# GINE's gathers add to edge rows already in their buffer; VectorE's addition of edge rows is gone

## The chip, the cores and the metric

One core of a Trainium2 chip runs the whole program. The metric is the device time of that core in microseconds, the median over runs of the same program. "Profile" is one execution taken by the hardware profiler; its times are us from the start of its span. PE is TensorE, DVE is VectorE, ACT is ScalarE, POOL is GpSimd, SP is the engine whose queue issues the plain DMAs.

## What is computed

Four graph layers in a row over 50000 nodes with 128 features and 12500 edges sorted by destination: GCN (L0), GAT (L1), a message passing net with four rounds (L2), and GINE (L3), each followed by a residual and a layer norm. The change lies in GINE:

```python
def _L3_gnn_ref(h, edge_index, edge_attr, eps, W1, g1, b1, W2, g2, b2):
    ...
    msg = jax.nn.relu(h[src] + edge_attr)
    aggr = jax.ops.segment_sum(msg, dst, num_segments=n)
    z = (1.0 + eps) * h + aggr
    z = jax.nn.relu(_batchnorm(z @ W1, g1, b1))
    z = z @ W2
    z = jax.nn.relu(_batchnorm(z, g2, b2))
    return z + h
```

All in float32. The edge part, `h[src] + edge_attr`, relu and the sum by destination, is what this document follows.

## The kernel before

Edges have slots in order of destination. A group is 512 slots, four times 128 partitions, so `EG` = 25 groups cover the edges; nodes without edges go through a dense chain (`NG` = 98 groups of up to 512 nodes) that runs beside all the edge phases. The phases gcn, gat, mpn and gine follow each other, as each gathers rows that the one before has stored.

The order of all this work is not written by hand. `add` (line 850) registers each step with its engine, an estimated duration, a rank, the steps that it comes after, and the PSUM banks that it fills or empties; `timetable` (line 54) plays the steps through once, gives each engine the ready step of least rank, and so fixes one list for each engine and the bank of each step. Engines then run their lists in order, and wait on semaphores for what is not done.

GINE's steps for group k are, with the buffer u = k mod 6 (`UM` = 6):

- `load` (SP): three DMAs of 256 KB, the group's own rows of `x3_table` into `mD[u]`, the row `keep_row` broadcast into `mK[u]`, and the edge attributes from `attr_slots` into `mX[u]` (lines 1305 to 1307). Each adds to the semaphore `edge_in`. From group 6 on SP waits for z of group k - 6.
- `gath` (POOL): four indirect DMAs (line 1158), each 128 rows of 512 bytes from `x3_table` by the index of the source node into a quarter of `mG[u]`, semaphore `edge_gathered`. From group 6 on POOL waits until T of group k - 6 has filled its bank.
- `edge` (DVE): mG = mG + mX, 128x512. It waits for gather and load; in the first six groups it also writes the ones beside `mT[u]`.
- `relu` (ACT, line 1774), `T` (PE, four transposes, line 719), `sum` (DVE, a scan along the slots, line 1803), `back` (PE, four transposes, line 725), `zrow` (DVE, line 1795), `z` (ACT, four activations, line 1782), `gram` (PE, four matmuls, line 1601), `store` (SP, line 1310).

POOL also has one step of the dense chain, `gain` (line 1361): it adds a row of constants to the normed rows, once ScalarE's `norm2` is done. The trace calls all the edge buffers `arena`, the table `x3_table` it calls `x_table`. When all z are stored, the block ends and the batch norm's moments are made from the gram matrix.

Of the kernel before, what the change touches and what calls it, by code (L numbers as in the profile page):

```python
# [113 lines left out]
def build(nc, a, out):  # L114
# [20 lines left out]
    with ctx:  # L135
# [518 lines left out]
        def nm(t):  # L654

            return t[:, 0:GC].rearrange("p (j d) -> p j d", j=4)
# [150 lines left out]
        def slot_rows(t, k, half=0):  # L807

            return t[bass.ds(k * GC + half * EP, GC), :].rearrange("(j p) d -> p j d", j=4)
# [40 lines left out]
        def add(key, engine, us, rank, *after, lag=0.0, fills=0, empties=()):  # L850

            work[key] = (engine, us, lag, rank, fills, empties, after)
# [180 lines left out]
        for k in range(EG):  # L1033
            n_, rank, U_ = "gine", GE + EG + ME + k, UM
            whole = [("mpn", "store", e_) for e_ in range(ME - EG, ME)]
            add((n_, "load", k), "SP", 1.2, rank, (n_, "z", k - U_), *(whole if k < U_ else [("mpn", "store", ME - EG + k)]), lag=2.5)
            add((n_, "gath", k), "POOL", 5.0, rank, (n_, "T", k - U_), *whole, lag=2.0)
            add((n_, "edge", k), "DVE", 0.7, rank, (n_, "gath", k), (n_, "load", k))
            add((n_, "relu", k), "ACT", 0.6, rank, (n_, "edge", k))
            add((n_, "T", k), "PE", 0.45, rank, (n_, "relu", k), fills=1)  # L1040
            add((n_, "sum", k), "DVE", 1.4, rank, (n_, "T", k), (n_, "sum", k - 1), (n_, "back", k - U_), empties=["T"])
            add((n_, "back", k), "PE", 0.45, rank, (n_, "sum", k), fills=1)
            add((n_, "zrow", k), "DVE", 0.7, rank, (n_, "back", k), empties=["back"])
            add((n_, "z", k), "ACT", 1.7, rank, (n_, "zrow", k), (n_, "gram", k - U_), (n_, "store", k - U_))
            add((n_, "gram", k), "PE", 0.95, rank, (n_, "z", k))
            add((n_, "store", k), "SP", 0.4, rank, (n_, "z", k), lag=2.5)
# [31 lines left out]
        with ExitStack() as main:  # L1078
# [10 lines left out]
            def wide(t):  # L1089
                return t[:, 0:GC]  # L1090
# [57 lines left out]
            def normalised(act, n, L, u, P, J, rows_, to):  # L1148

                _, _, _, rstd, shift = norm_small(L, u, P, J)  # L1150
                act.wait_ge(S("shifts"), n)
                for j in range(J):
                    ins = nc.scalar.activation(to[0:P, j, :], rows_[0:P, j, :], ACTF.Identity, bias=shift[:, j:j + 1],  # L1153
                                               scale=rstd[:, j:j + 1])
                ins.then_inc(S("normed"), 1)

            def row_gather(frm, to, index):
                return nc.gpsimd.indirect_dma_start(out=to, out_offset=None, in_=frm,  # L1158
                                                    in_offset=bass.IndirectOffsetOnAxis(ap=index, axis=0))
# [26 lines left out]
            with nc.Block() as block:  # L1186
                @block.sync
                def _(sp):
# [107 lines left out]
                    def gine(step, k):  # L1296
                        u = k % UM
                        if step == "load":
                            if k < UM:
                                sp.wait_ge(S("attr_in"), 16)  # L1300
                                edge_stored_all(sp, "mpn", ME - EG, EG)
                            else:
                                sp.wait_ge(S("normed"), turn["gine", "z", k - UM])
                                sp.wait_ge(S(f"edge_stored{slot['mpn', ME - EG + k]}"), stored_n["mpn", ME - EG + k])
                            sp.dma_start(nm(mD[u]), slot_rows(x3_table, k)).then_inc(S(f"edge_in{u}"), 16)
                            sp.dma_start(wide(mK[u]), keep_cols(k)).then_inc(S(f"edge_in{u}"), 16)
                            sp.dma_start(nm(mX[u]), slot_rows(attr_slots, k)).then_inc(S(f"edge_in{u}"), 16)
                        else:
                            sp.wait_ge(S("normed"), turn["gine", "z", k])
                            sp.dma_start(slot_rows(z_slots, k), with_one(mT[u])[:, :, 0:D]).then_inc(S(f"edge_stored{u}"), 16)  # L1310
# [9 lines left out]
                def _(pool):  # L1320
# [105 lines left out]
                    def gine(step, k):  # L1426
                        u = k % UM
                        if k == 0:
                            edge_stored_all(pool, "mpn", ME - EG, EG)
                        if k >= UM:  # L1430
                            b, n = bank["gine", "T", k - UM][0]
                            pool.wait_ge(S(f"filled{b}"), n)
                        tick(pool)
                        for j in range(4):
                            row_gather(x3_table, nm(mG[u])[:, j, :], idx[:, 4 * k + j:4 * k + j + 1]).then_inc(S(f"edge_gathered{u}"), 16)

                    stages = {"dense": dense, "src": src, "place": place, "fetch": fetch, "once": once, "gcn": gcn, "gat": gat, "mpn": mpn,
                              "gine": gine}
# [182 lines left out]
                def _(act):  # L1621
# [148 lines left out]
                    def gine(step, k):  # L1770
                        u = k % UM
                        if step == "relu":
                            act.wait_ge(S("edge_rows"), k + 1)
                            nc.scalar.activation(wide(mG[u]), wide(mG[u]), ACTF.Relu).then_inc(S("edge_relu"), 1)
                        else:
                            b, n = bank["gine", "back", k][0]
                            act.wait_ge(S(f"drained{b}"), n)
                            if k >= UM:
                                act.wait_ge(S("gram_added"), turn["gine", "gram", k - UM])
                                act.wait_ge(S(f"edge_stored{u}"), stored_n["gine", k - UM])  # L1780
                            for j in range(4):
                                ins = nc.scalar.activation(with_one(mT[u])[:, j, 0:D], nm(mD[u])[:, j, :], ACTF.Copy,
                                                           scale=last[:, 4 * k + j:4 * k + j + 1])
                            ins.then_inc(S("normed"), 1)
# [6 lines left out]
                def _(dve):  # L1791
# [207 lines left out]

                    def gine(step, k):  # L2000
                        u = k % UM
                        if step == "edge":
                            dve.wait_ge(S(f"edge_gathered{u}"), gathered_n["gine", k])
                            dve.wait_ge(S(f"edge_in{u}"), loaded_n["gine", k])
                            if k < UM:
                                nc.vector.memset(with_one(mT[u])[:, :, D:D + 1], 1.0)
                            tt(wide(mG[u]), wide(mG[u]), wide(mX[u]), ALU.add).then_inc(S("edge_rows"), 1)
                        elif step == "sum":
                            b, n = bank["gine", "T", k][0]
                            dve.wait_ge(S(f"filled{b}"), n)  # L2010
                            if k:
                                dve.wait_ge(S(f"drained{bank['gine', 'T', k - 1][0][0]}"), bank["gine", "T", k - 1][0][1])
                            if k >= UM:
# [371 lines left out]
```

## Time and profile before

| | us |
|---|---|
| median of 3 runs | 3889.31 |
| lowest and highest | 3882.12, 3897.0 |
| the profiled execution | 3890.96 |
| its span, first to last instruction | 3889.3 |

| engine | busy us | share of the span | instructions |
|---|---|---|---|
| PE | 2845.4 | 73% | 14557 |
| DVE | 2373.7 | 61% | 7905 |
| ACT | 2478.8 | 64% | 5332 |
| POOL | 1921.1 | 49% | 1984 |

The shares are means over phases with different limits. What the change is worth is read from GINE's edge phase, which lies between 2741.93 us (its first load) and 2899.32 us (its last z). A window gives busy times in a stretch, a timeline the instructions in order of time with the idle time ahead of each and who ended it.

### The profile page before, as it was taken

To read this page: it belongs to the slowest core of one execution; us is meant where nothing else is said; L and a number is where in the kernel's file an instruction comes from. 1 tells how busy PE (TensorE), PEld (TensorE's weight loads), DVE (VectorE), ACT (ScalarE), POOL (GpSimd) and SP (SyncE) were. 2 spreads that over 40 slices of the span, in tenths; PEclk is the share of its full clock that TensorE was granted. 3 is DMA by queue.
4 is the path that set the end of the run, shared out by engine and by line. 5 is a ranking of instruction groups with operands and counts; after the bars stand their busy time and mean duration, and the time that the engine had idled before them with its cause. 6 is when DMAs were issued, how large, how long until landed. Compare 5 with 4: busy or idle time off the path is not lost. (4 is left out here: it accounts for less than half of the span.)

```text
span 3889.3 us, 54783 instructions
## 1 busy us (share of the span) xinstructions
PE 2845.4 (73%) x14557; PEld 2003.8 (52%) x14557; DVE 2373.7 (61%) x7905; ACT 2478.8 (64%) x5332; POOL 1921.1 (49%) x1984
## 2 busy tenths in 40 slices
PE   0476977988876877878889999977759999943310
PEld 0254755666755555555566667655544444423210
DVE  2653544578889777778777787778741111168741
ACT  0375878876654756656577777777726566679831
POOL 0387777366765654545266768670640000034476
PEclk9998988999986989888899999998969999965555
DMA  3222277476767212222156666663663343479740
GB/s 97 67 44 71 80 230 208 142 200 194 224 182 204 76 52 62 65 60 57 41 170 189 186 177 200 175 179 103 198 171 121 124 129 129 133 255 309 264 141 31
DMA packets 656286, 558.07 MB, mean 143 GB/s; under 512 B 60613, under 2 KB 525123, under 8 KB 655887
## 3 DMA queue, kind: packets, MB, share of 16 engines
q1 hardware_dynamic: 608034, 471.09, 39.9%
q0 software_dynamic: 48000, 84.01, 8.2%
q8 instruction: 110, 1.80, 0.2%
q14 instruction: 142, 1.16, 0.1%
HBM read 341.34 MB, written 221.49 MB: 145 GB/s over the span
## 5 line engine op out<-in xcount | busy, mean ns | idle before, releaser
L1158 POOL DMA_INDIRECT arena<-mpn_table,idx x400 | 433.7, 1084 | 148.5 <-issue 117.4
L1153 ACT ACTIVATE dense_x<-dense_rows,dense_shift,dense_rstd 128x128 f32<-128x128 f32 x1176 | 478.7, 484 | 21.5 <-DVE dense_shift L1146 20.9
L719 PE MATMUL bank<-ident,arena 128*128 128x128 f32 x1700 | 274.0, 300 | 219.7 <-DMA arena<-in_x,src_i 37.7
L719 PEld LDWEIGHTS bank<-ident,arena 128*128 128x128 f32 x1700 | 215.7, 155 | 299.7 <-issue 187.6
L2206 DVE BATCH_NORM_STATS2 ystat<-t 128x512 f32 (+2 forms) x123 | 85.2, 693 | 421.5 <-ACT t L2196 421.5
L1158 POOL DMA_INDIRECT arena<-gcn_table,idx x300 | 286.9, 956 | 106.2 <-issue 93.5
L725 PE MATMUL bank<-ident,t 128*128 128x128 f32 x492 | 118.8, 423 | 287.4 <-ACT t L2328 287.3
L1798 DVE TENSOR_TENSOR arena<-arena 128x512 f32<-128x512 f32 x350 | 268.6, 775 | 91.6 <-ACT arena L1632 72.1
L1626 ACT COPY arena<-bank 128x512 f32<-128x512 f32 x375 | 211.2, 581 | 171.1 <-PE bank L719 98.5
L1803 DVE TENSOR_TENSOR_SCAN arena<-arena 128x512 f32<-128x512 f32 x192 | 253.9, 1322 | 53.5 <-ACT arena L1730 33.8
L784 ACT ACTIVATE O<-t,shift,rstd 128x128 f32<-128x128 f32 x492 | 200.1, 480 | 121.8 <-POOL shift L771 121.7
L744 PE MATMUL bank<-t,V 128*128 128x512 f32 (+1 forms) x592 | 268.5, 600 | 7.3 <-ACT t L2187 7.2
L731 PE MATMUL bank<-bias,ones_bf 128*128 128x512 bf16 x519 | 207.6, 400 | 83.6 <-ACT arena L1626 22.5
L1123 DVE BATCH_NORM_STATS2 dense_st<-dense_rows 128x6 f32<-128x128 f32 x1176 | 256.5, 281 | 10.1
L2223 POOL TENSOR_TENSOR small<-small 128x1 f32<-128x1 f32 x1 | 0.6, 556 | 516.3 <-DVE small L2253 516.3
L725 PEld LDWEIGHTS bank<-ident,t 128*128 128x128 f32 x492 | 95.3, 220 | 311.0 <-ACT t L2328 174.3
L1626 ACT COPY dense_cols<-bank 128x512 f32<-128x512 f32 (+1 forms) x294 | 168.4, 580 | 83.8 <-PE bank L719 81.4
L1361 POOL TENSOR_TENSOR dense_hidden<-dense_x,c_all 128x512 f32<-128x512 f32 x98 | 120.8, 1234 | 203.6 <-ACT dense_x L1153 202.6
L744 PE MATMUL bank<-dense_cols,Wg 128*128 128x512 f32 x392 | 201.1, 621 | 20.5 <-ACT dense_cols L1626 14.6
L1798 DVE TENSOR_TENSOR arena<-arena,bank 128x512 f32<-128x512 f32 x225 | 148.3, 678 | 83.1 <-PE bank L736 80.5
L767 POOL TENSOR_TENSOR rstd<-vpe,neg_half 128x4 f32<-128x4 f32 x123 | 124.5, 1012 | 146.1 <-DVE vpe L761 146.0
L1632 ACT ACTIVATE dense_hidden<-bank,cb 128x512 f32<-128x512 f32 x196 | 133.1, 683 | 71.1 <-PE bank L744 69.7
(268 smaller groups left out, 7958.1 us busy)
## 6 DMA issues: line engine op xcount, KB each, us to landing
arena<-keep_row SPq DMA_DIRECT2D x225, 256.0 KB, 4.7
mpn_table<-arena SPq DMA_DIRECT2D x150, 256.0 KB, 3.4
gcn_table<-arena SPq DMA_DIRECT2D x125, 256.0 KB, 2.9
y_cols<-t SPq DMA_DIRECT2D x122, 256.0 KB, 2.1
t<-y_cols SPq DMA_DIRECT2D x122, 256.0 KB, 4.2
arena<-mpn_table SPq DMA_DIRECT2D x100, 256.0 KB, 3.2
dense_rows<-in_x SPq DMA_DIRECT2D x97, 256.0 KB, 3.3
x_nodes<-dense_x SPq DMA_DIRECT2D x97, 256.0 KB, 3.7
```

The source lines that it names most:

```text
L719: ins = nc.tensor.transpose(bank[:, j * P:(j + 1) * P], src[0:P, j, :], ident[0:P, 0:P])
L725: ins = nc.tensor.transpose(bank[0:P, j * D:(j + 1) * D], cols[:, j * P:(j + 1) * P], ident[:, :])
L731: nc.tensor.matmul(bank[0:P, 0:J * D].rearrange("p (j d) -> p j d", j=J), ones_bf[:, 0:P], bias3[:, row, :].unsqueeze(1).to_broadcast([128 ...
L744: ins = nc.tensor.matmul(bank[:, 0:C], w, cols[:, 0:C], start=(i == 0), stop=(i == len(parts) - 1))
L784: ins = nc.scalar.activation(dst[0:P, j, :], src[0:P, j, :], ACTF.Identity, bias=shift[u][0:P, j:j + 1], scale=rstd[u][0:P, j:j + 1])
L1123: ins = nc.vector.bn_stats(st[:, j, :], rows_[0:P, j, :])
L1153: ins = nc.scalar.activation(to[0:P, j, :], rows_[0:P, j, :], ACTF.Identity, bias=shift[:, j:j + 1], scale=rstd[:, j:j + 1])
L1158: return nc.gpsimd.indirect_dma_start(out=to, out_offset=None, in_=frm, in_offset=bass.IndirectOffsetOnAxis(ap=index, axis=0))
L1626: nc.scalar.copy(to, psum[b][:, 0:to.shape[1]]).then_inc(S(f"drained{b}"), 1)
L1632: nc.scalar.activation(to, psum[b][:, 0:to.shape[1]], ACTF.Relu, bias=bias).then_inc(S(f"drained{b}"), 1)
L1798: return nc.vector.tensor_tensor(out_, in0, in1, op)
L1803: return nc.vector.tensor_tensor_scan(summed(to), d0, d1, start, op0, op1)
```

## The change

The edge attributes are loaded straight into `mG[u]`, where the gathered rows go. POOL's gathers get `compute_op=ALU.add`: each of the four indirect DMAs adds the row that it fetches to what lies in the buffer. The step `edge` on VectorE is gone, and ScalarE's `relu` waits for the gathers themselves. POOL no longer waits for T of group k - 6 but for load k, which comes after z of group k - 6. The ones beside `mT[u]` are written by `sum`, which also waits for the load now. `mX` isn't used by GINE any more.

```diff
-            add((n_, "gath", k), "POOL", 5.0, rank, (n_, "T", k - U_), *whole, lag=2.0)
-            add((n_, "edge", k), "DVE", 0.7, rank, (n_, "gath", k), (n_, "load", k))
-            add((n_, "relu", k), "ACT", 0.6, rank, (n_, "edge", k))
+            add((n_, "gath", k), "POOL", 5.0, rank, (n_, "load", k), *whole, lag=2.0)
+            add((n_, "relu", k), "ACT", 0.6, rank, (n_, "gath", k))
...
+            def row_add(frm, to, index):
+                return nc.gpsimd.indirect_dma_start(out=to, out_offset=None, in_=frm, compute_op=ALU.add,
+                                                    in_offset=bass.IndirectOffsetOnAxis(ap=index, axis=0))
...
-                            sp.dma_start(nm(mX[u]), slot_rows(attr_slots, k)).then_inc(S(f"edge_in{u}"), 16)
+                            sp.dma_start(nm(mG[u]), slot_rows(attr_slots, k)).then_inc(S(f"edge_in{u}"), 16)
...
-                        if k >= UM:
-                            b, n = bank["gine", "T", k - UM][0]
-                            pool.wait_ge(S(f"filled{b}"), n)
+                        pool.wait_ge(S(f"edge_in{u}"), loaded_n["gine", k])
                         tick(pool)
                         for j in range(4):
-                            row_gather(x3_table, nm(mG[u])[:, j, :], idx[:, 4 * k + j:4 * k + j + 1]).then_inc(S(f"edge_gathered{u}"), 16)
+                            row_add(x3_table, nm(mG[u])[:, j, :], idx[:, 4 * k + j:4 * k + j + 1]).then_inc(S(f"edge_gathered{u}"), 16)
...
-                            act.wait_ge(S("edge_rows"), k + 1)
+                            act.wait_ge(S(f"edge_gathered{u}"), gathered_n["gine", k])
...
-                        if step == "edge":
-                            dve.wait_ge(S(f"edge_gathered{u}"), gathered_n["gine", k])
+                        if step == "sum":
+                            b, n = bank["gine", "T", k][0]
+                            dve.wait_ge(S(f"filled{b}"), n)
                             dve.wait_ge(S(f"edge_in{u}"), loaded_n["gine", k])
                             if k < UM:
                                 nc.vector.memset(with_one(mT[u])[:, :, D:D + 1], 1.0)
-                            tt(wide(mG[u]), wide(mG[u]), wide(mX[u]), ALU.add).then_inc(S("edge_rows"), 1)
```

As the steps changed, the timetable gives other orders from GINE's start on. POOL's row of GINE gathers (four DMAs a group) and dense additions, first before, then after:

```order
381 L1158 DMA arena<-x_table,idx 128x128 x4
382 L1361 TENSOR_TENSOR dense_hidden<-dense_x,c_all 128x512
383 L1158 DMA arena<-x_table,idx 128x128 x8
384 L1361 TENSOR_TENSOR dense_hidden<-dense_x,c_all 128x512
385 L1158 DMA arena<-x_table,idx 128x128 x4
386 L1361 TENSOR_TENSOR dense_hidden<-dense_x,c_all 128x512
387 L1158 DMA arena<-x_table,idx 128x128 x16
388 L1361 TENSOR_TENSOR dense_hidden<-dense_x,c_all 128x512
389 L1158 DMA arena<-x_table,idx 128x128 x12
390 L1361 TENSOR_TENSOR dense_hidden<-dense_x,c_all 128x512
391 L1158 DMA arena<-x_table,idx 128x128 x12
392 L1361 TENSOR_TENSOR dense_hidden<-dense_x,c_all 84x512
```

```order
381 L1157 DMA arena<-x_table,idx 128x128 x4
382 L1364 TENSOR_TENSOR dense_hidden<-dense_x,c_all 128x512 x2
383 L1157 DMA arena<-x_table,idx 128x128 x12
384 L1364 TENSOR_TENSOR dense_hidden<-dense_x,c_all 128x512
385 L1157 DMA arena<-x_table,idx 128x128 x8
386 L1364 TENSOR_TENSOR dense_hidden<-dense_x,c_all 128x512
387 L1157 DMA arena<-x_table,idx 128x128 x12
388 L1364 TENSOR_TENSOR dense_hidden<-dense_x,c_all 128x512
389 L1157 DMA arena<-x_table,idx 128x128 x12
390 L1364 TENSOR_TENSOR dense_hidden<-dense_x,c_all 84x512
391 L1157 DMA arena<-x_table,idx 128x128 x52
```

The last dense addition moved from behind gather 13 to ahead of gather 12.

TensorE's row for groups 13 to 18, behind the last matmuls of the dense chain (L719 is T, L725 back, L1601 or L1602 gram; four instructions a step), first before, then after:

```order
3184 L719 MATMUL bank<-ident,arena 128x128 x8
3185 L725 MATMUL bank<-ident,arena 128x128 x8
3186 L1601 MATMUL bank<-arena 128x129 x8
3187 L719 MATMUL bank<-ident,arena 128x128 x8
3188 L725 MATMUL bank<-ident,arena 128x128 x8
3189 L1601 MATMUL bank<-arena 128x129 x8
3190 L719 MATMUL bank<-ident,arena 128x128 x4
3191 L725 MATMUL bank<-ident,arena 128x128 x4
3192 L719 MATMUL bank<-ident,arena 128x128 x4
3193 L1601 MATMUL bank<-arena 128x129 x4
3194 L725 MATMUL bank<-ident,arena 128x128 x4
3195 L1601 MATMUL bank<-arena 128x129 x4
```

```order
3183 L719 MATMUL bank<-ident,arena 128x128 x4
3184 L725 MATMUL bank<-ident,arena 128x128 x4
3185 L719 MATMUL bank<-ident,arena 128x128 x4
3186 L1602 MATMUL bank<-arena 128x129 x4
3187 L725 MATMUL bank<-ident,arena 128x128 x4
3188 L1602 MATMUL bank<-arena 128x129 x4
```

Before, the pairs 13-14 and 15-16 stood T, T, back, back, gram, gram, and the four pairs from 17 on T, back, T, gram, back, gram; now all six pairs from 13 on stand in the second way.

On VectorE each `sum` was followed by an addition of edge rows (L1798) for the next group; before and after:

```order
3301 L1798 TENSOR_TENSOR arena<-arena 128x512
3302 L1803 SCALAR_TENSOR_TENSOR arena<-arena,bank 128x512
3303 L1798 TENSOR_TENSOR arena<-arena 128x512
3304 L1795 SCALAR_TENSOR_TENSOR arena<-arena,eps,bank 128x512
3305 L1803 SCALAR_TENSOR_TENSOR arena<-arena,bank 128x512
3306 L1795 SCALAR_TENSOR_TENSOR arena<-arena,eps,bank 128x512
```

```order
3287 L1804 SCALAR_TENSOR_TENSOR arena<-arena,bank 128x512
3288 L1796 SCALAR_TENSOR_TENSOR arena<-arena,eps,bank 128x512
3289 L1804 SCALAR_TENSOR_TENSOR arena<-arena,bank 128x512
3290 L1796 SCALAR_TENSOR_TENSOR arena<-arena,eps,bank 128x512
```

Only sum and zrow are left there, in turn.

## Rows read from the trace of the kernel before

**Rows 1.** Windows: length, busy us by engine (instructions), PEclk, DMA share, GB/s.

```profile
2750.00:2875.00 125.00, 89.28 (x533) 75.86 (x533) 81.90 (x200) 69.25 (x186) 94.89 (x96) 0.82 0.87 249
2875.00:2900.00 25.00, 14.48 (x69) 11.88 (x70) 9.88 (x11) 8.07 (x23) 4.07 (x4) 0.66 0.22 56
```

**Rows 2.** Groups on POOL, 2735 to 2905: count, busy us, mean ns, idle.

```profile
L1158 POOL DMA_INDIRECT arena<-x_table,idx x100 | 98.0, 980 | 53.5 <-issue 29.0 <-DMA x_table<-arena 24.2 <-PE bank L719 0.3
L1361 POOL TENSOR_TENSOR dense_hidden<-dense_x,c_all 128x512 f32<-128x512 f32 x5 | 5.9, 1188 | 3.1 <-ACT dense_x L1153 3.1
L1361 POOL TENSOR_TENSOR dense_hidden<-dense_x,c_all 84x512 f32<-84x512 f32 x1 | 1.2, 1181 | 0.0
```

**Rows 3.** POOL in order of time: start, us, instruction, idle before.

```profile
2742.43 0.97 POOL L1158 DMA_INDIRECT arena<-x_table,idx  x1 [24.17 <-DMA x_table<-arena]
...
2789.39 1.18 POOL L1361 TENSOR_TENSOR dense_hidden<-dense_x,c_all 128x512 f32<-128x512 f32 x1 [3.06 <-ACT dense_x L1153]
...
2838.74 0.95 POOL L1158 DMA_INDIRECT arena<-x_table,idx  x1 [0.30 <-issue]
...
2878.80 1.23 POOL L1158 DMA_INDIRECT arena<-x_table,idx  x1 [0.30 <-issue]
```

**Rows 4.** SP's queue in time: loads of group 0, store 18, load 24.

```profile
2741.93 0.36 SPq L1305 DMA_DIRECT2D arena<-x_table  x1
...
2742.89 0.43 SPq L1307 DMA_DIRECT2D arena<-attr_slots  x1
...
2863.40 0.38 SPq L1310 DMA_DIRECT2D z_slots<-arena  x1
...
2864.96 0.49 SPq L1307 DMA_DIRECT2D arena<-attr_slots  x1
```

**Rows 5.** VectorE's group of edge additions, 2735 to 2905 us.

```profile
L1798 DVE TENSOR_TENSOR arena<-arena 128x512 f32<-128x512 f32 x25 | 20.5, 820 | 12.7 <-DMA arena<-x_table,idx 9.0 <-issue 3.7
```

**Rows 6.** All engines in order of time: groups 21 and 22, next T.

```profile
2878.54 0.67 DVE L1798 TENSOR_TENSOR arena<-arena 128x512 f32<-128x512 f32 x1
...
2880.22 1.28 ACT L1782 ACTIVATE arena<-arena,last 128x128 f32<-128x128 f32 x4 [0.34 <-DVE arena L1795]
...
2881.55 2.09 PE L1601 MATMUL bank<-arena 128*128 128x129 f32 x8 [0.90 <-ACT arena L1782]
...
2884.53 0.75 DVE L1795 SCALAR_TENSOR_TENSOR arena<-arena,eps,bank 128x512 f32<-128x512 f32 x1 [2.56 <-PE bank L725]
...
2885.31 1.28 ACT L1782 ACTIVATE arena<-arena,last 128x128 f32<-128x128 f32 x4 [3.81 <-DVE arena L1795]
...
2886.64 2.09 PE L1601 MATMUL bank<-arena 128*128 128x129 f32 x8 [2.15 <-ACT arena L1782]
...
2888.52 1.06 PE L719 MATMUL bank<-ident,arena 128*128 128x128 f32 x4
```

**Rows 7.** ScalarE in order of time: z of 13-14, 15-16, 24.

```profile
2839.37 2.44 ACT L1782 ACTIVATE arena<-arena,last 128x128 f32<-128x128 f32 x8 [3.97 <-DVE arena L1795]
...
2848.73 2.44 ACT L1782 ACTIVATE arena<-arena,last 128x128 f32<-128x128 f32 x8 [3.21 <-DVE arena L1795]
...
2898.04 1.28 ACT L1782 ACTIVATE arena<-arena,last 128x128 f32<-128x128 f32 x4 [3.81 <-DVE arena L1795]
```

**Rows 8.** VectorE in order of time: additions of groups 9 and 16.

```profile
2805.10 2.29 DVE L1798 TENSOR_TENSOR arena<-arena 128x512 f32<-128x512 f32 x1 [2.72 <-DMA arena<-x_table,idx]
...
2844.16 0.69 DVE L1798 TENSOR_TENSOR arena<-arena 128x512 f32<-128x512 f32 x1 [3.29 <-DMA arena<-x_table,idx]
```

**Rows 9.** DMA, 2735 to 2905 us: POOL's queue, and median us to landing.

```profile
q0 software_dynamic: 3200, 6.56, 14.1%
...
arena<-attr_slots SPq DMA_DIRECT2D x25, 256.0 KB, 6.3
```

**Rows 10.** Groups on POOL over the whole span.

```profile
L1158 POOL DMA_INDIRECT arena<-mpn_table,idx x400 | 433.7, 1084 | 148.5 <-issue 117.4 <-DMA mpn_table<-arena 29.3 <-PE bank L744 1.1
...
L1323 POOL DMA_INDIRECT node_slot<-slot_f,dst_s x100 | 97.8, 978 | 29.1 <-issue 29.1
```

More of the change, by code:

```diff
@@ L2006, in gine @@
                                 nc.vector.memset(with_one(mT[u])[:, :, D:D + 1], 1.0)
-                            tt(wide(mG[u]), wide(mG[u]), wide(mX[u]), ALU.add).then_inc(S("edge_rows"), 1)
-                        elif step == "sum":
-                            b, n = bank["gine", "T", k][0]
-                            dve.wait_ge(S(f"filled{b}"), n)
                             if k:
```

## The prediction

> **What bounds the kernel now.** GINE's edge phase is a stage of its own inside a long span, so I read it by windows first: between 2750 and 2875 us POOL is busy 94.89 of 125 us, VectorE 81.90, ScalarE 69.25, and the 16 DMA engines 0.87 [rows 1]. No engine is full by busy time, so the next view is POOL's own groups: 100 gathers of 980 ns with 29.0 us of issue gaps, that is 1.27 us apiece and 5.08 us per group of four, and six additions of dense rows [rows 2]. In order of time POOL goes without a pause from 2742.43, but for 3.06 us before a dense addition, to 2880.03 (2878.80 + 1.23) [rows 3]. So POOL sets the pace of the stage's middle. It doesn't set its end: the last z runs to 2899.32 (2898.04 + 1.28), 19.3 us after POOL is done [rows 7], while the gather of group 16 is answered 4.47 us after its last issue (2839.69 to 2844.16) [rows 3, 8]. The timeline of that tail is the view that decides. In a pair of groups z of the first (2880.22) releases gram (2881.55), which the back transposes of the second stand behind on TensorE; zrow follows (2884.53), z (2885.31), gram (2886.64), and only then TensorE comes to the next pair's T (2888.52) [rows 6]. Four such pairs run from 2851.17 (2848.73 + 2.44) to 2899.32: 12.04 us a pair, against POOL's 10.2 [rows 7, 2]. TensorE's granted clock there is 0.66, a mean between its two levels of 1.2 and 2.4 GHz; gram's eight matmuls take 2.09 us and a transposing group 1.06 [rows 1, 6].
>
> **What the addition costs now.** It is 25 TENSOR_TENSORs, 820 ns mean, 20.5 us in all, with 12.7 us of idle ahead of them, 9.0 of it for gathers that haven't landed [rows 5]. That idle is no gain: ScalarE's relu will wait for the same landing. In the tail the add of 2878.54 stands between sum and zrow of its neighbour group, yet it ends (2879.21) before z's chain moves on, and the next T waits for gram, not for it [rows 6]. I cost its removal at nothing in the tail, 0.7 us at the first groups' latency.
>
> **Term 1, the start.** Gather 0 now starts beside load 0: SP issues its first row at 2741.93, the edge rows at 2742.89, and POOL starts at 2742.43 [rows 3, 4]. After the change it adds to rows that must be there. Edge rows land 6.3 us (median) after issue [rows 9]: 2742.89 + 6.3 = 2749.2, so POOL's stream starts 6.8 us late. Between 2742 and 2750 nothing else of POOL is on a path that ends the stage; the dense additions queued behind gather 0 belong to a chain that ends well ahead of the tail.
>
> **Term 2, POOL's queue to group 12.** In the new order all six dense additions (POOL) stand ahead of gather 12, where five stood. Thirteen groups at 5.08 are 66.0 us, six additions of 1.19 with their gap of 0.15 are 8.0, and I keep the 3.06 us of waiting [rows 2, 3]. That puts the end of gather 12 at 2749.2 + 77.1 = 2826.3. The last addition now waits for a norm that stands on ScalarE behind the relu of group 10, which itself waits for gather 10 to land; that costs between 0 and 6 us (a landing of 4.5 less what POOL has queued, up to a landing and a norm), and I take 3: 2829.3. Landing 4.5 and the way from an edge row to z 7.0 (2844.16 to 2851.17), less the add's 0.7: z of group 12 ends at 2840.1 [rows 7, 8].
>
> **Term 3, the tail.** TensorE's new order has six pairs (groups 13 to 24) of the slow pattern, T, back, T, gram, back, gram, where four stood; the two pairs ahead had two Ts and two backs together. Of those the trace shows one at 9.4 us (2841.81 to 2851.17) [rows 7]. Six pairs at 12.04 are 72.2: the stage ends at 2912.3 instead of 2899.3, so +13.0 us before anything is charged for the adding itself. Bounds: 11.5 a pair, the mean with the 9.4 pair in it (57.5/5), and no wait in term 2, give +7; 12.7 (the last pair, 2886.59 to 2899.32, rows 6 and 7) and the full 6 give +20.
>
> **Term 4, adding in the DMA.** No row of before shows an accumulating DMA. On POOL a plain gather takes 980 ns here and 1084 in the MPN stage [rows 2, 10]; the low bound is a gain of 0.03 us each (950 ns undisturbed [rows 3], when VectorE's adds no longer run beside it), the high bound a second set of descriptors, +0.98 us each. I take +0.1, nearest to what one indirect DMA differs from another here: 52 DMAs up to group 12, +5.2 us; behind that the pairs' 12.04 hides it until a group of four costs over 6.0. Landing: software packets take 14.1% of 16 engines over 170 us, 383 us of engine time for 3200 packets, 0.12 us each [rows 9]. Doubling them adds under 0.3 us a DMA; I take +1 us of landing with the read of the destination, felt twice through in-order ScalarE: +2. And the engines are already 0.87 busy [rows 1], so loads land somewhat later: +2. Sum of term 4: +9, between -3 and +100.
>
> On the read side the trace has 6.56 MB of gathered bytes at 14.1% of the engines [rows 9]. The Trainium skill, Collectives: The Full Stack, "The bandwidth ceiling: the fold count and why AG ≠ RS ≠ AR", says that an add in the DMA needs two source reads, both on the same ring, so that the operation ran at half a copy's rate. By it the gathers' share would double, 24 us more engine time against 16 us free in rows 1's window (0.13 x 125), and 8 us would show in place of my 2: the sum would be 6 us higher.
>
> **Sum.** 13.0 + 9 = +22 us on the profiled execution's 3890.96: 3912.9. The median of the runs shown is 1.65 us lower, which gives 3911. About 19.4 us (0.5%) is what a measurement of this kernel can tell from no change, so the forecast lies just over that line.
>
> **Rivals.**
> - The adding is dear on POOL. Price: at +0.5 us a DMA a group costs 7.1 us, over the pairs' 6.0, so POOL bounds to the end: 2749.2 + 25 x 7.1 + 8.0 + 3.1 + 4.5 + 1 + 6.3 = 2949.6, or +50: 3939; with descriptors doubled (+0.98), +98: 3987. It decides the tail from +0.23 us a DMA. For it: nothing in the trace bounds that cost. Against: a scatter of 4-byte elements takes 978 ns on POOL and a gather of 512-byte rows 980 [rows 2, 10], so kinds differ little there. 20%.
> - The removed add was in the way after all, and the time is not slower. Price: if the pairs go at POOL's 10.2 once VectorE has no add between sum and zrow, gathers bound to the end: 2749.2 + 127 + 8.0 + 3.1 + 4.5 + 6.3 = 2898.1, 1 us less than now; with 0.03 us less per gather, -4: 3885 to 3889. It decides if less than about 2 us of the 12.04 stand on gram and z. For it: the add took 2.29 us instead of 0.69 at 2805.10, beside a POOL addition [rows 8], and 12.7 us of idle stand ahead of it. Against: rows 6. 20%.
> - The load loop closes. A load now needs z of six groups before, and a gather needs the load: 1.6 us of issue (2863.40 store to 2864.96), 6.3 landing, 5.1 gather, up to 19.3 to z, 32.3 us in all for six groups, 5.4 a group [rows 4, 9, 7]. That is under 6.0, so it doesn't bind; with landings 8 us later it is 40.3, or 6.7 a group, and 18 groups x 0.7 are +13 on top of the forecast: 3924. 5%.
>
> About the second rival a page agrees with the 2.29 us: the Trainium skill, SBUF — State Buffer, "Who interferes with whom", has a VectorE instruction with two SBUF inputs contend with a GpSimd instruction that reads SBUF. By it the change gives back 25 x 0.13 = 3.3 us at most (820 against 690 ns), which would stand only where the add is on the path.
>
> **Chances.** Forecast 55%, dear adding 20%, not slower 20%, loop 5%. Range: the forecast's own is 3896 to 3925; the second rival takes it down to 3892 with half its weight, the first up to 3952. Over +19.4 us: a little over half of the forecast's (0.30) and all of the first and last (0.25), 0.55; within: the rest, 0.42; faster needs more than the second rival gives, 0.03.
>
> **What would show it.** VectorE 25 instructions fewer. First gather about 2749 (on before's time axis), six pairs at 12 us from group 13 on, POOL's gather at 1.05 to 1.1 us. A gather over 1.25 us speaks for the first rival, pairs at 10 us for the second, POOL idle until edge rows or z's loads land for the third. If the stage's length, from the first load to the last z, isn't some 22 us more than 157.4, the sum is wrong.

## The result: slower by 54.9 us, and where the time went

The changed kernel takes 3940.64 us (median of 4 runs, 3935.39 to 3944.51), beside 3885.72 us for the kernel before in the same session (4 runs, 3877.3 to 3897.0). The ratio is 1.0139, with a 95% interval of 1.0108 to 1.0170 (by the ratio +54.0 us, by the two medians +54.9). The forecast was 3911, +22 us: the sign was right and the size wrong.

I read the profile after in the same order as the one before. First the windows, beside [rows 1], with one more for the stage's tail:

```profile
2750.00:2875.00 125.00, 73.37 (x437) 61.05 (x436) 55.03 (x167) 58.30 (x156) 105.30 (x70) 0.82 0.79 184
2875.00:2900.00 25.00, 12.59 (x60) 10.00 (x60) 7.30 (x7) 5.90 (x16) 21.04 (x14) 0.71 0.86 192
2875.00:2950.00 75.00, 39.62 (x170) 32.08 (x171) 21.50 (x21) 18.70 (x51) 57.41 (x37) 0.59 0.66 135
```

POOL is busier (105.30 against 94.89 us of 125) and has fewer instructions done (70 against 96). Every other engine does less work in the same stretch, and the DMA engines are at 0.79 in place of 0.87. From 2875 to 2900 us, where POOL had 4.07 us of work left before, it is now 84% busy. So POOL now has work to the end of the stage. Its groups, beside [rows 2]:

```profile
L1157 POOL DMA_INDIRECT arena<-x_table,idx x100 | 155.6, 1556 | 61.0 <-DMA arena<-attr_slots 32.4 <-issue 28.5
L1364 POOL TENSOR_TENSOR dense_hidden<-dense_x,c_all 128x512 f32<-128x512 f32 x5 | 8.3, 1784 | 0.0
L1364 POOL TENSOR_TENSOR dense_hidden<-dense_x,c_all 84x512 f32<-84x512 f32 x1 | 1.2, 1177 | 0.0
```

An adding gather takes 1556 ns where a copying one took 980: 0.576 us more, 57.6 us for a hundred. The issue gaps are the same (28.5 and 29.0 us). The 32.4 us of waiting for data are nearly all the stage's start (31.52 in the rows below); after it no gap ahead of a gather is longer than the usual 0.30 us. POOL in order of time, beside [rows 3], and SP's first loads, beside [rows 4]:

```profile
2744.62 0.36 SPq L1308 DMA_DIRECT2D arena<-x_table  x1
2745.04 0.49 SPq L1309 DMA_DIRECT2D arena<-keep_row  x1
2745.58 0.43 SPq L1310 DMA_DIRECT2D arena<-attr_slots  x1
```

```profile
2751.19 1.60 POOL L1157 DMA_INDIRECT arena<-x_table,idx  x1 [31.52 <-DMA arena<-attr_slots]
...
2756.82 1.55 POOL L1157 DMA_INDIRECT arena<-x_table,idx  x1 [0.30 <-DMA arena<-attr_slots]
2757.80 2.90 POOL L1364 TENSOR_TENSOR dense_hidden<-dense_x,c_all 128x512 f32<-128x512 f32 x2
2760.86 1.55 POOL L1157 DMA_INDIRECT arena<-x_table,idx  x1 [0.16 <-issue]
...
2941.82 1.55 POOL L1157 DMA_INDIRECT arena<-x_table,idx  x1 [0.30 <-issue]
```

The first gather starts 6.57 us after the first load was issued, where it was 0.50 before (2741.93 to 2742.43). From there POOL issues without a pause to 2943.37 (2941.82 + 1.55): 192.2 us, against 137.6 before (2742.43 to 2880.03). The tail, beside [rows 6, 7]:

```profile
2879.10 1.28 ACT L1783 ACTIVATE arena<-arena,last 128x128 f32<-128x128 f32 x4 [3.81 <-DVE arena L1796]
...
2946.01 0.63 ACT L1775 ACTIVATE arena<-arena 128x512 f32<-128x512 f32 x1 [7.75 <-DMA arena<-x_table,idx]
2946.55 1.26 ACT L1783 ACTIVATE arena<-arena,last 128x128 f32<-128x128 f32 x4
...
2951.49 1.28 ACT L1783 ACTIVATE arena<-arena,last 128x128 f32<-128x128 f32 x4 [3.68 <-DVE arena L1796]
```

The relu of group 24 waits 7.75 us for its gather, and the last z ends at 2952.77 (2951.49 + 1.28), only 9.4 us after POOL is done, where 19.3 us were left before. From the z of group 14 (2879.10) to that of group 24 (2951.49) five pairs go by, 14.5 us each in the mean, close to POOL's two groups of 7.44; TensorE's 12.04 us are no longer what sets them.

| part of the stage | before | after | difference |
|---|---|---|---|
| first load to first gather | 0.50 | 6.57 | +6.1 |
| first gather to last gather's end | 137.6 | 192.2 | +54.6 |
| last gather's end to last z's end | 19.3 | 9.4 | -9.9 |
| stage, first load to last z's end | 157.4 | 208.2 | +50.8 |
| first load's place in the span | 2741.93 | 2744.62 | +2.7 |

The two last lines make +53.5 us, which is what the spans differ by (3942.8 and 3889.3). The last line is not the change's doing: over all the profiles of this document the first load lies anywhere from 2733.6 to 2756.7 us, in kernels that are the same up to there, and from the last z to the end of the span it is 989 to 991 us in each. So a stage's length tells more of a kernel than the span of one execution. The 54.6 in the middle is the 57.6 of the gathers less the 3.06 us pause before a dense addition [rows 3], which is gone.

POOL's own DMA queue, 2735 to 2960 us, beside [rows 9]:

```profile
q0 software_dynamic: 14400, 6.56, 24.3%
```

These are the same 6.56 MB, in 144 packets a gather where there were 32, and in 0.243 x 16 x 225 = 875 us of engine time where there were 383.

### The profile page after: what moved, and what is told of

It reads as the page before. It is cut to its first block and busy times, and to the rows that moved or that the text cites. A ratio compares the mean times of both kernels' runs of the same rounds, so it can differ in the third digit from the quotient of the medians.

```text
span 3942.8 us, 54754 instructions
## 1 busy us (share of the span) xinstructions
PE 2851.4 (72%) x14557; PEld 2003.9 (51%) x14557; DVE 2350.4 (60%) x7880; ACT 2474.8 (63%) x5332; POOL 1969.3 (50%) x1984
## 3 DMA queue, kind: packets, MB, share of 16 engines
q14 instruction: 141, 1.16, 0.1%
## 5 line engine op out<-in xcount | busy, mean ns | idle before, releaser
L719 PE MATMUL bank<-ident,arena 128*128 128x128 f32 x1700 | 273.0, 299 | 261.9 <-ACT arena L1775 54.9
L719 PEld LDWEIGHTS bank<-ident,arena 128*128 128x128 f32 x1700 | 213.3, 153 | 345.5 <-issue 236.8
L725 PE MATMUL bank<-ident,t 128*128 128x128 f32 x492 | 118.8, 423 | 288.1 <-ACT t L2326 285.6
L1799 DVE TENSOR_TENSOR arena<-arena 128x512 f32<-128x512 f32 x325 | 243.8, 758 | 84.1 <-ACT arena L1633 77.4
L725 PEld LDWEIGHTS bank<-ident,t 128*128 128x128 f32 x492 | 95.3, 220 | 311.7 <-ACT t L2326 174.7
L1157 POOL DMA_INDIRECT arena<-x_table,idx x100 | 155.6, 1556 | 61.0 <-DMA arena<-attr_slots 32.4
```

Source lines behind the costliest of these rows:

```text
L719: ins = nc.tensor.transpose(bank[:, j * P:(j + 1) * P], src[0:P, j, :], ident[0:P, 0:P])
L725: ins = nc.tensor.transpose(bank[0:P, j * D:(j + 1) * D], cols[:, j * P:(j + 1) * P], ident[:, :])
L1799: return nc.vector.tensor_tensor(out_, in0, in1, op)
```

## The experiments

My theory after the result: the time went to POOL, 0.58 us for each adding DMA, and terms 1 to 3 stand as forecast beneath it. The rivals: the new order of the engines' work does most of it, or the doubled load on the DMA engines does, or the wait for loads. Ratios are to the kernel before, run beside the kernel in question; its median was 3893.38 us beside the first four kernels below, 3892.48 beside the next four and 3887.28 beside the last two. A difference in us is that median times the ratio less one, with its 95% interval in brackets; the two medians differ by up to 2 us more or less. A stage's length is from one profile each.

### The changed kernel without the adding

```diff
-                            row_add(x3_table, nm(mG[u])[:, j, :], idx[...])...
+                            row_gather(x3_table, nm(mG[u])[:, j, :], idx[...])...
```

> The changed kernel with its new waits and new order, but the gathers copy and don't add (so the edge attributes are left out of the result). Theory A (the adding is dear on POOL, 0.6 us more for each of 100 gathers): POOL's gathers fall back to about 0.95 us and the stage from the first load to the last z from 208 us to between 160 and 170; the time is 5 to 13 us over the kernel before. Theory B (the new wait for the load and the new order cost it): the time stays over +40 us, though a gather takes 0.95 us again.

Measured: 3907.34 us, ratio 1.0032 (1.0020 to 1.0043), +12.5 us (7.8 to 16.7). POOL's group, and ScalarE's z of groups 12, 14, 20, 22 and 24:

```profile
L1161 POOL DMA_INDIRECT arena<-x_table,idx x100 | 94.6, 946 | 61.6 <-DMA arena<-attr_slots 34.0 <-issue 27.3
```

```profile
2843.21 1.28 ACT L1783 ACTIVATE arena<-arena,last 128x128 f32<-128x128 f32 x4 [2.65 <-DVE arena L1796]
...
2852.92 1.27 ACT L1783 ACTIVATE arena<-arena,last 128x128 f32<-128x128 f32 x4 [2.47 <-DVE arena L1796]
...
2889.95 1.28 ACT L1783 ACTIVATE arena<-arena,last 128x128 f32<-128x128 f32 x4 [3.81 <-DVE arena L1796]
...
2901.46 1.28 ACT L1783 ACTIVATE arena<-arena,last 128x128 f32<-128x128 f32 x4 [3.82 <-DVE arena L1796]
...
2913.74 1.28 ACT L1783 ACTIVATE arena<-arena,last 128x128 f32<-128x128 f32 x4 [3.81 <-DVE arena L1796]
```

This kernel has all that terms 1 to 3 speak of, and nothing of term 4. In time it costs what they add up to, 13.0; its stage in the profile is 166.7 us, 9.3 longer than before. From group 14's z (2852.92) to group 24's (2913.74) five pairs go by, 12.16 us each, where the forecast had 12.04; the pair ahead of them (2843.21 to 2852.92) took 9.7. With the adding taken away some 42 of the 54.9 us are gone.

### The kernel before, with the wait for the load alone

```diff
+                        pool.wait_ge(S(f"edge_in{u}"), loaded_n["gine", k])
                         tick(pool)
                         for j in range(4):
                             row_gather(x3_table...
```

> The kernel before with one wait more: POOL's gather of group k also waits until load k has landed; VectorE still adds and the order is the old one. Both theories: the first gather starts some 6 us after the first load's issue instead of 0.5 us. Theory A: nothing else waits, +3 to +8 us. Theory B: the load loop closes, POOL stands idle in the middle of the stage too, over +20 us.

Measured: 3898.43 us, ratio 1.0018 (1.0009 to 1.0028), +7.0 us (3.5 to 10.9). The first gather starts 7.3 us after the first load (2741.48 to 2748.82), which is term 1's wait of 6.8 beyond the old 0.5. The time agrees with it, and would agree with half of it too: in this profile the stage is 3.3 us longer (160.7), as the pause before a dense addition was 1.5 us in place of 3.1 and the tail 3.2 us shorter. Later POOL has one gap of 1.50 us in its gathers; the load loop doesn't close.

### Half of the gathers add

```diff
-                            row_add(x3_table...
+                            (row_add if j < 2 else row_gather)(x3_table...
```

> The changed kernel, but only the first two of a group's four gathers add, the other two copy (half of the edge attributes are left out). Theory A: 50 gathers of 1.55 and 50 of 0.95 us, 6.3 us a group, so POOL still bounds and the stage ends about 27 us before that of the changed kernel: +22 to +30 us against before. A rival by which the cost lies in the DMA engines or in landings would not show in POOL's durations, and would leave more than half of the loss.

Measured: 3921.33 us, ratio 1.0077 (1.0059 to 1.0094), +30 us (23 to 37). POOL's two groups:

```profile
L1157 POOL DMA_INDIRECT arena<-x_table,idx x50 | 78.1, 1562 | 46.6 <-DMA arena<-attr_slots 32.7 <-issue 13.6
L1161 POOL DMA_INDIRECT arena<-x_table,idx x50 | 49.3, 986 | 15.2 <-issue 15.2
```

Both kinds stand in one stretch, at the same load on every engine, and only the adding ones are long. Half the dose lies between +12.5 and +54.9: the first fifty cost 17.5 us over no adding, the second fifty 25 more. The first are cheaper since a part of them falls into the time that the tail had in hand. POOL's stream, from the first gather to the end of the last, is 136.8 us without adding, 165.6 here and 192.2 in the changed kernel; from its end to the last z it is 23.1, 10.8 and 9.4 us. So the first fifty lengthen the stream by 28.8 us and the tail gives 12.3 back; the second fifty lengthen it by 26.6 and get 1.4 back.

### The kernel before, with POOL kept busy before each gather

```diff
                         for j in range(4):
+                            nc.gpsimd.memset(fill[:, :], 0.0).then_inc(S("fills"), 1)
+                            pool.wait_ge(S("fills"), S.at("fills", 4 * k + j + 1))
                             row_gather(x3_table...
```

`fill` is a tile of 1 x 512.

> The kernel before (gathers copy, VectorE adds) with one small memset on POOL ahead of each of GINE's 100 gathers, whose price x the trace will show (0.3 to 0.8 us with its own handoff). No DMA is added and no wait on a load. Theory A: the stage grows by 100x less the 10 to 13 us that the tail had in hand, so with x = 0.6 the time is +45 to +50 us, like the change. A rival that puts the loss on DMA engines, landing or waits expects much less.

Measured: 3927.45 us, ratio 1.0092 (1.0077 to 1.0108), +36 us (30 to 42).

```profile
L1159 POOL DMA_INDIRECT arena<-x_table,idx x100 | 96.8, 968 | 28.4 <-POOL fill L1436 26.8 <-issue 1.6
L1436 POOL MEMSET fill<- 1x512 f32 x100 | 51.4, 514 | 25.0 <-DMA x_table<-arena 24.9
```

Half a microsecond on POOL per gather, with no adding, no new order, no wait for loads, and no change of the DMA traffic, costs most of what the change costs. So POOL's time alone is enough for a loss of this size. POOL's stream in this kernel is 182.8 us long (2750.19 to 2932.99), 45.2 more than before, and the last z ends 11.2 us behind it in place of 19.3, so the stage is 37 us longer. The +45 to +50 that I expected were for 0.6 us a gather; it came out as 0.45. The last gather and the last z:

```profile
2932.04 0.95 POOL L1159 DMA_INDIRECT arena<-x_table,idx  x1 [0.27 <-POOL fill L1436]
```

```profile
2942.93 1.28 ACT L1785 ACTIVATE arena<-arena,last 128x128 f32<-128x128 f32 x4 [3.81 <-DVE arena L1798]
```

### Fewer rows per gather: copying and adding

```diff
-                            row_gather(x3_table, nm(mG[u])[:, j, :], idx[:, 4 * k + j:4 * k + j + 1])...
+                            row_gather(x3_table, nm(mG[u])[0:64, j, :], idx[0:64, 4 * k + j:4 * k + j + 1])...
```

> The kernel before, but each of GINE's gathers fetches 64 rows (partitions 0 to 63) instead of 128; the upper half of the source rows is left out. Only POOL's duration of a gather matters here (0.95 us with 128 rows). If it is paid by the row, about 0.5 us; if by the instruction, 0.9 us or more.

```diff
-                            row_add(x3_table, nm(mG[u])[:, j, :], idx[:, 4 * k + j:4 * k + j + 1])...
+                            row_add(x3_table, nm(mG[u])[0:64, j, :], idx[0:64, 4 * k + j:4 * k + j + 1])...
```

> The changed kernel with 64 rows an adding gather (1.55 us with 128 rows); the upper half of the source rows is left out. Theory A1, the adding is paid by the row (a second set of read descriptors): 0.3 us over the copying gather of 64 rows. Theory A2, a fixed price of the adding form: 0.6 us over it. The stage should fall from 208 us to 170 or below by A1, to about 200 by A2.

Measured, one execution each: 3895.73 and 3938.43 us; only POOL's durations are read here. POOL's groups, copying and adding:

```profile
L1158 POOL DMA_INDIRECT arena<-x_table,idx x100 | 93.0, 930 | 54.8 <-issue 28.9 <-DMA x_table<-arena 25.5 <-PE bank L719 0.3
```

```profile
L1157 POOL DMA_INDIRECT arena<-x_table,idx x100 | 142.8, 1428 | 61.4 <-DMA arena<-attr_slots 32.9 <-issue 28.4
```

With half the rows, and half the bytes, an adding gather is still 0.50 us dearer than a copying one (1428 against 930 ns), where it was 0.58 to 0.61 with all of them (1556 against 980 or 946). That lies between the two theories (0.3 and 0.6), nearer to the second. Taking half of the rows away takes 0.08 to 0.11 us off the surcharge. If that goes on in a straight line, about 0.2 us of the 0.6 go with the 128 rows and 0.4 are there per DMA, an estimate from these two points. So most of what POOL pays doesn't follow the bytes added.

### More load on the DMA engines

```diff
+            mZ, = pieces(UM * 6, UM, 1)
...
                             sp.dma_start(nm(mX[u]), slot_rows(attr_slots, k))...
+                            sp.dma_start(nm(mZ[u]), slot_rows(attr_slots, k))...
```

> The kernel before with a fourth load of 256 KB for each group on SP's queue (the edge attributes once more, into a spare buffer that VectorE's addition also waits for). It puts 6.55 MB more through the DMA engines in the stage, as much as the adding reads again, and nothing on POOL. Theory A: within 3 us of the kernel before, or at most some 5 us for later landings. If the load of the DMA engines were what the change pays for, over +20 us.

Measured: 3890.14 us, ratio 0.9993 (0.9983 to 1.0004), -3 us (-7 to +2). The window, beside [rows 1]:

```profile
2750.00:2875.00 125.00, 88.13 (x551) 73.87 (x549) 81.62 (x203) 71.34 (x189) 96.84 (x100) 0.86 1.07 304
```

A fourth load of 256 KB per group brings the DMA share from 0.87 to 1.07 and the rate from 249 to 304 GB/s. That is 0.20 x 16 x 125 = 400 us of engine time more in the window, about as much as the adding takes (492 more, in a longer stage). POOL has 100 instructions in the window where it had 96, and the time doesn't move. The crowding that I charged 2 us for costs nothing that can be measured.

### The old order with the other parts of the change

```diff
-            add((n_, "gath", k), "POOL", 5.0, rank, (n_, "load", k), *whole, lag=2.0)
-            add((n_, "relu", k), "ACT", 0.6, rank, (n_, "gath", k))
+            add((n_, "gath", k), "POOL", 5.0, rank, (n_, "T", k - U_), *whole, lag=2.0)
+            add((n_, "edge", k), "DVE", 0.7, rank, (n_, "gath", k), (n_, "load", k))
+            add((n_, "relu", k), "ACT", 0.6, rank, (n_, "edge", k))
...
         order, bank = timetable(work, BANKS)
+        order["DVE"] = [key for key in order["DVE"] if key[1] != "edge"]
```

The edit is made to the changed kernel. First with gathers that copy (`row_gather` in place of `row_add`), so that no edge row is added anywhere:

> The changed kernel with copying gathers (as in e1_plain), run in the order of the kernel before with VectorE's additions struck out, so that wait and missing addition are as in e1_plain and only the order differs. Against e2_wait it differs by the missing addition alone. If the new order has a price of its own (my term 3), it lies some 5 us under e1_plain; if the removed addition was in the way in the tail, it lies under e2_wait by 5 us or more; if it wasn't, within 2 us of e2_wait, that is +5 to +9 us against before.

Measured: 3896.84 us, ratio 1.0015 (1.0003 to 1.0028), +5.8 us (1.2 to 10.9). It differs from the second experiment in that VectorE's addition is gone, in the buffer that the edge rows go to, and in where the ones beside `mT` are written, and from it in time by -1.2 us, with intervals that overlap over most of their width. So in time the addition was worth nothing that shows, as I had costed it, though a few us stay possible. The profiles show where such a gain would lie. POOL's gathers, with VectorE's additions (second experiment) and without (here):

```profile
L1158 POOL DMA_INDIRECT arena<-x_table,idx x100 | 98.1, 981 | 62.8 <-DMA arena<-attr_slots 35.7 <-issue 25.7 <-DMA arena<-keep_row 0.9
```

```profile
L1163 POOL DMA_INDIRECT arena<-x_table,idx x100 | 94.5, 945 | 61.4 <-DMA arena<-attr_slots 34.3 <-issue 27.0
```

The 36 ns a gather are 3.6 us of the 4.4 by which POOL's stream is shorter here (137.3 and 132.9 us), and the stage is 154.8 us in place of 160.7. They come from a few long gathers. In the five kernels that copy and have VectorE's additions (the one before and four of the experiments) 38 of the 500 gathers take over 1.15 us, and every one of them starts while such an addition runs, as that of 2878.80 does (1.23 us), 0.26 us into the addition of 2878.54 [rows 3, 6]. In the three whose gathers all copy and that have no such additions (this one, the first experiment and the last) no gather is that long.

Against the first experiment, which has the new order, it is 6.7 us faster. The intervals overlap from 8 to 11 us, but the traces point the same way: from the last gather's end to the last z's end 14.9 us here and 23.1 there.

Then the old order with gathers that add:

> Edit: the changed kernel (adding gathers, POOL's wait for load k) with the engines' order of the kernel before (VectorE's addition struck out of it). Theory (POOL's stream of 100 adding gathers at 1.55 us ends last, the others have slack): the order matters little, POOL's stream stays 192 to 195 us, the time is +47 to +56 over the kernel before, within 8 of the changed kernel (+55). Rival (the new order of VectorE's dense additions is a part of the loss, as the pair of copying kernels had it with 5 to 8 us): +42 to +48.

Measured: 3940.77 us, ratio 1.0136 (1.0120 to 1.0153), +53 us (47 to 59). POOL, its group and its last gather:

```profile
L1159 POOL DMA_INDIRECT arena<-x_table,idx x100 | 155.5, 1555 | 62.0 <-DMA arena<-attr_slots 32.7 <-issue 29.3
```

```profile
2931.93 1.55 POOL L1159 DMA_INDIRECT arena<-x_table,idx  x1 [0.30 <-issue]
```

The stream is 192.1 us long (2741.36 to 2933.48), to 0.1 us that of the changed kernel, and the stage 209.4 beside 208.2. The interval of the time alone would leave room for the rival's 48; the stage doesn't. With POOL's stream this long the order of the others is worth nothing, the 6.7 us included; they are no term to be added to POOL's.

### One adding DMA per group in place of four

```diff
-                            sp.dma_start(nm(mG[u]), slot_rows(attr_slots, k))...
...
                         for j in range(4):
-                            row_add(x3_table...
+                            row_gather(x3_table...
+                        for g in [k - 1] * (k > 0) + [k] * (k == EG - 1):
+                            pool.wait_ge(S(f"edge_gathered{g % UM}"), gathered_n["gine", g] - 16)
+                            nc.gpsimd.dma_start(nm(mG[g % UM]), slot_rows(attr_slots, g), accum_op=ALU.add)...
```

The engines' order is again the old one, and POOL waits for T of group k - 6 as before, not for a load.

> Edit: the kernel before's order with VectorE's addition struck out; the four gathers of a group copy as in the kernel before, and one direct (not indirect) DMA per group on POOL, accum add of the group's 512 edge rows (256 KB), is issued one group late, after its gathers have landed; SP's load of edge rows is dropped. The result is the full computation. Theory (the price of adding is POOL's, per indirect DMA, about 0.6 us each): one adding DMA in place of four should leave POOL at 4 x 0.95 + 1 to 2.5 us plus up to 1 us of waiting for the landing, 5.5 to 7.2 us a group against 7.44 in the changed kernel, so 137 to 180 us for the stage's POOL stream against 192 and 138; the time lies at +0 to +40 over the kernel before, most likely +15, and under the changed kernel by 15 or more. Rival (the price follows the bytes that are added, whichever instruction does it: 4 x 0.6 = 2.4 us a group on top in any form): POOL 3.8 + 0.9 + 2.4 = 7.1 us a group or more, +45 over the kernel before, within 10 of the changed one.

Measured: 3929.44 us, ratio 1.0104 (1.0083 to 1.0126), +40 us (32 to 49). POOL's groups and its queue, 2735 to 2960 us:

```profile
L1163 POOL DMA_INDIRECT arena<-x_table,idx x100 | 98.8, 988 | 54.7 <-issue 29.1 <-DMA x_table<-arena 25.5
L1442 POOL DMA_DIRECT2D arena<-attr_slots x25 | 36.2, 1450 | 1.8 <-DMA arena<-x_table,idx 1.8
```

```profile
q0 software_dynamic: 16400, 13.12, 34.3%
```

An adding DMA of 512 rows (256 KB) takes POOL 1450 ns, less than one of 128 rows with indices (1556). POOL's group is 4 x 0.988 + 1.16 of gaps + 1.45 = 6.6 us in place of 7.44, and its stream 177.3 us (2743.91 to 2921.21). POOL's side is as the theory has it: 5.5 to 7.2 us a group, and not 2.4 us of adding on top of a DMA. What a direct DMA of this size costs POOL when it only copies, no run shows. The time is not as I expected: I had +15, with 15 or more under the changed kernel, and got +40, at the end of my range, and 11 us under the changed kernel in the old order, run beside it. The stream came out near the upper end of the 137 to 180 us that I had for it, 39.7 longer than before, and only 5.9 of that came back in the tail (13.4 us in place of 19.3), so the stage is 33.8 us longer. It is the best form of adding in the DMA that I tried, and still slower than VectorE's addition.

## Why the prediction was wrong

**What bounds the kernel**: right. POOL in the middle, TensorE's pairs in the tail; the copying kernel's pairs at 12.16 us and the loss by POOL's memsets alone show both.

**The addition's removal at nothing**: right as far as the times tell. The two kernels that differ in it are 1.2 us apart, within their intervals. On VectorE's path nothing came of it; POOL's gathers became 36 ns shorter, which is the low bound of term 4 (0.03 us each). The Trainium skill, SBUF — State Buffer, "Who interferes with whom", has a VectorE instruction with two SBUF inputs contend with a GpSimd instruction that reads SBUF, by which I held up to 3.3 us possible. The times can't tell 1.2 us from that.

**Term 1**, +6.8 for the start: right. The trace of after shows +6.1, and in the kernel before the wait alone starts POOL 6.8 us later and costs 7.0 us of time (3.5 to 10.9).

**Terms 2 and 3**, with term 1 +13.0: right as a sum where gathers copy (+12.5, though the stage of that profile is 9.3 longer), and nearly by the mechanism that they named. The wait for the last dense addition, to which I gave 3 us, was 1.9, and of the six slow pairs five went at 12.16 us and the first at 9.7; z of group 12 to that of group 24 took 70.5 us where I had 72.2. That the times agree to 0.5 us is luck within an interval of 9 us. In the changed kernel these terms don't show, except the start: POOL's longer stream covers them, and the tail gave 9.9 us back. POOL's additions have no idle ahead of them there.

**Term 4**, +0.1 us a gather on POOL: this is the step that failed. I argued that an adding DMA would differ from a copying one as one indirect DMA differs from another here (978 to 1084 ns). It measured +0.58 us (1556 against 980 ns), inside the bounds that I had (-0.03 to +0.98) and past the +0.23 from which I had POOL bound the stage to its end. By my own working of the first rival the time at +0.5 was 3939; the kernel took 3940.64. That they agree so closely is in part luck: with the measured 0.576 the same working gives 7.38 us a group and 3946. It carries 3.1 us of pause that is gone, and 11.8 us from the last gather to the end of the last z where 9.4 were measured. The mechanism was named, with a chance of 20%, and the reason for so small a chance, that kinds of indirect DMA cost alike, was drawn from rows which all copy. The term's two other parts charged 2 us each and nothing came of them: the landing got no longer (the last relu starts 2.64 us after the last gather's end, 2943.37 to 2946.01, and no relu in the stage more than 6.2 us after its own; the 4.47 before were for a copying one), and the 2 us for crowding are nothing by the experiment with the fourth load.

**The rule on the read side.** The Trainium skill, Collectives: The Full Stack, "The bandwidth ceiling: the fold count and why AG ≠ RS ≠ AR", has an add in the DMA run at half a copy's rate for its two source reads. The engine time of the gathers went from 383 to 875 us, 2.3 times, which agrees with the rule in size. It doesn't show the rule's reason, as the packets also went from 32 to 144 a gather. The 8 us that I derived from it don't follow: with gathers spread over a longer stage the share fell to 0.79, and even 1.07 cost nothing with the fourth load. What decided was not the engines that move the rows, but the one that issues them.

**The second rival** (not slower, as VectorE's add was in the way) falls: without it the tail's pairs went at 12.16 us in the new order and at 11.1 in the old one (the last four, 2857.93 to 2902.25; 11.9 with it, 2854.74 to 2902.18), not at the 10.2 that the rival needs. **The third** (the load loop) falls: after the first gather POOL waits for no load beyond its usual gap of 0.30 us.

## What to carry to other kernels

An add that moves from an idle-enough compute engine into a DMA isn't free: here it moved 0.58 us per DMA to POOL, which set the pace, for an addition on VectorE that nobody waited for. Before such a move, count the DMAs that POOL issues in the stage and how much longer each may get before POOL bounds the stage to its end (here 0.23 us, the prediction's estimate), and measure one adding DMA alone if no row shows its price. If it must be added in a DMA, fewer and larger ones cost POOL less: one direct adding DMA of 512 rows took 1.45 us, and having four gathers of 128 rows add in place of copy took 2.3 (4 x 0.576).

## What the runs showed of the hardware

- An indirect DMA that adds takes POOL 1.55 us, one that copies 0.95 to 0.98, for 128 rows of 512 bytes. With 64 rows it is 1.43 and 0.93, so most of the surcharge of 0.5 to 0.6 us doesn't go with the rows.
- It moves its bytes in more packets: 144 a gather in place of 32 with 128 rows, and 528 for the direct one of 512 rows ((16400 - 3200) / 25), so one a row and 16 more in both. The gathers' engine time is 2.3 times as long for the same bytes.
- A dense addition behind an adding gather begins, by its record, 0.98 us into that gather (2757.80 against 2756.82). Five of the six last 1784 ns in the mean in place of 1188; the sixth (84x512) begins behind its gather and takes 1177. The extra 0.6 us is an overlap of records and costs the stream nothing.
- A copying gather on POOL can take 1.2 to 1.5 us in place of 0.95 while VectorE adds two buffers in SBUF (38 such gathers of 500 in five kernels with these additions, all of them starting during one; none of 300 in the three kernels without).
- The DMA engines showed a share of 1.07 over 125 us, at 304 GB/s, with no loss of time.
